# Two-layer cross-attention on eight cores: VectorE's order around the second head's maximum, and the banks of the last pair

## The chip, the cores and the metric

The kernel runs on the 8 cores of one Trainium2 chip, each with its own part of the work and none waiting for another. The metric is the device time of the slowest core in microseconds (us). TensorE does the matrix multiplications, VectorE and ScalarE read its results from PSUM, GpSimd works on SBUF alone, and SyncE issues the DMAs.

## The reference

The input x (4 x 256 rows of 256) first passes one plain attention over a context of 512 rows, and then two cross-attention layers of 16 heads with a head size of 128, each behind a layer norm, and a small MLP at the end. What each layer computes, cut from the reference:

```python
qh = (q_in @ wq + bq).reshape(b, q_len, H, K)
kh = (kv_in @ wk + bk).reshape(b, t, H, K)
vh = (kv_in @ wv + bv).reshape(b, t, H, K)
kh = jnp.concatenate([kh, jnp.broadcast_to(bias_k, (b, 1, H, K))], axis=1)
vh = jnp.concatenate([vh, jnp.broadcast_to(bias_v, (b, 1, H, K))], axis=1)
logits = jnp.einsum("bqhk,bthk->bhqt", qh, kh) / scale
weights = jax.nn.softmax(logits, axis=-1)
ctx = jnp.einsum("bhqt,bthk->bqhk", weights, vh).reshape(b, q_len, H * K)
return ctx @ wo + bo
```

Each core has 128 query rows of one batch entry and that entry's 512 context rows. Everything is fp32. The kernel gets that precision out of TensorE by splitting each operand into a high part (a rounded copy, "hi") and a low part (what the rounding lost, "lo"), and by multiplying hi by lo, hi by hi and lo by hi.

## The kernel before

**Pairs and steps.** A layer's 16 heads are taken as 8 pairs, numbered 1 to 8 in the first layer and 9 to 16 in the second (`LAST` is 16). A layer's loop runs over steps a = 0 to 8 with n = n0 + a. In step a, TensorE makes the scores of pair n + 1, transposes the softmax probabilities of pair n, mixes the context with them, and turns pair n - 1 into its output. ScalarE and VectorE work on the pieces of three pairs at once. Each engine's program is a list written by hand in this loop, so what stands behind what on an engine is the order of the calls in the source, and the engines meet at semaphores.

**Keys or g.** For the first five pairs of a layer the keys are computed and the scores are queries times keys. For the last three pairs there are no keys: TensorE forms g, the queries times the key weights (`q_times_k`, lines 1089 and 1090, a group of four matmuls per head), and the scores are context times g. These three g are formed in steps a = 3, 4 and 5 of each layer (`forms_g`), one step and more ahead of their scores. The two heads of a pair take turns in the same half of the PSUM tensor g_ps. So the second head's four matmuls wait until VectorE has read the first head's result for its low part, `g_parts_lo` (semaphore g_lo), and a wait for q_lo stands between the two:

```python
def q_times_k(n, h=0):
    pe.wait_ge(g_lo, g_heads_through(n, h) - 1)
    pe.wait_ge(q_lo, n + 1)
```

In steps 3 and 4 these four matmuls stand in the middle of the context mix, between its two halves of 12 matmuls (`mix_context`, line 1169, with q_times_k as `between`). In step 5 they stand behind its 24.

**VectorE.** `g_parts_lo` is two instructions: the rest of g against its high part into c_raw (line 737, reads g_ps and ScalarE's gS), then the low part of gS (line 739), which waits for the first. `maximum` (line 751) is the row maximum of a head's 512 scores, and `shift_of` (line 760) turns it into the exponent's bias; it waits for the maximum's result by a semaphore of VectorE's own (`chain`). `mix_first` (line 804), `mix_second` (809) and `mix_lo` (814) add the value biases to the head outputs and make their low part. `sums` (771, 773, 776) normalizes the probabilities, and `probsT_lo` (788) makes the low part of their transpose. In steps 3 to 5 the order is probsT_lo, g_parts_lo of the first head, maximum of the second head of pair n + 1, mix_first, shift_of, mix_second.

**ScalarE.** `exps` (line 499) is the exponent of one head and waits for its shift. Behind the second head's exponent stand, in this order, `mix_hi` (549, the high part mixS that TensorE's `attention_out` waits for), the high part of the second g (487), and the exponents of the bias logits (504). `split_hi` (472) makes the high part of a weight block; GpSimd makes its low part (378) as soon as it is there. `cmix_hi` (537) and VectorE's `cmix_lo` (793) take the mixed context out of PSUM, and `value_biases` (529) reads bcast_ps.

**The last pair.** Pair 16 has its own functions. `last_transposes` (line 1145) transposes the probabilities in four chunks of 128 columns, each into another bank: `last_pT` names them. `last_probsT_hi` (511) and `last_probsT_lo` (782) take them out chunk by chunk, and `last_mix` (1181) writes its two halves into two banks, `last_cmix`. The first chunk uses pT_ps[:, 0], which is also bcast_ps, so the transposes wait until ScalarE's value_biases of pair 15 has read it (v_add_done). Before them TensorE runs one filler matmul into q_bank (line 1270). ScalarE and VectorE take out the mixed context of pair 15 (cmS) ahead of the chunks, and the last mix waits for that (c_lo), since its first half goes to the bank where it lies.

## Time and profile before

| what | us |
|---|---|
| time, median of 2 runs (212.84 and 213.03) | 212.94 |
| time of the profiled execution | 212.93 |
| its span on the slowest core, core 3 | 211.0 |
| spans of the eight cores | 210.3 to 211.0 |
| TensorE matmuls busy | 203.3 |
| TensorE weight loads busy | 182.4 |
| VectorE, ScalarE, GpSimd busy | 166.4, 143.3, 129.6 |

The span is from the first to the last instruction of a core. The profiled execution's time has 1.93 us more than its span. TensorE's granted clock was full in all 40 slices. PE is TensorE's matmuls, PEld its weight loads, of which one stands ahead of every matmul, DVE is VectorE, ACT is ScalarE and POOL is GpSimd. A row with x2 is two instructions in a row, and its duration runs from the first one's start to the last one's end.

### The profile page before, as it was taken

What the parts mean: (1) busy time and instruction counts of PE and PEld (TensorE: products, weight loads), DVE (VectorE), ACT (ScalarE), POOL (GpSimd) and SP (SyncE); (2) the same over time, 40 slices, a digit from 0 to 9 for tenths busy, and PEclk for the clock granted to TensorE, in tenths of its full rate; (3) what the DMA queues carried; (4) which work ended last, traced back from release to release, by engine and by line L of the source; (5) the groups of instructions that cost most, each with busy time, mean ns of one, the idle gap of its engine ahead of it and who ended that gap; (6) DMA issues with size and microseconds to landing.
All of it is one profiled execution on the core that took longest, in us unless ns stands there. A gap on an engine that the chain in (4) does not pass through costs nothing.

```text
span 211.0 us, 5498 instructions; the slowest of 8 cores (210.3 to 211.0 us)
## 1 busy us (share of the span) xinstructions
PE 203.3 (96%) x1370; PEld 182.4 (86%) x1370; DVE 166.4 (79%) x404; ACT 143.3 (68%) x313; POOL 129.6 (61%) x199
## 2 busy tenths in 40 slices
PE   6999999999999999999999999999999999999994
PEld 5877777899899898989887889989999998989884
DVE  1489878889999888898846688999998887984442
ACT  3578378678887776788846366977876767665440
POOL 1029459659979676739881532699896665729200
PEclk9999999999999999999999999999999999999999
DMA  6893779884548654353300058238512071200000
GB/s 108 282 322 92 214 161 354 273 220 119 193 133 173 199 129 134 118 139 116 99 0 3 20 187 267 81 99 189 213 25 102 2 144 57 101 3 0 0 3 25
DMA packets 11756, 26.91 MB, mean 128 GB/s; under 512 B 1456, under 2 KB 6336, under 8 KB 11728
## 3 DMA queue, kind: packets, MB, share of 16 engines
q1 hardware_dynamic: 11728, 26.57, 43.7%
q8 instruction: 13, 0.21, 0.5%
q14 instruction: 15, 0.12, 0.2%
HBM read 26.42 MB, written 0.15 MB: 126 GB/s over the span
## 4 chain that ended last, share of the span: by engine, by line
PE 87%; DVE 4%; ACT 4%; issue 3%; POOL 0%; DVEq 0%; ACTq 0%; POOLq 0%
PE cmix_ps L1169 18%; PE scores_ps L1026 18%; PE q_bank L1026 8%; PE pT_ps L1132 7%; PE pT_ps L1026 6%; PE x_ps L1192 6%; PE g_ps L1026 5%; PE scores_ps L1270 3%; PE cmix_ps L1026 2%; PE x_ps L1026 2%; PE q_bank L1052 2%; PE pT_ps L1152 1%; PE q_bank L1270 1%; PE pT_ps L1398 1%; ACT cT_raw L499 1%
## 5 line engine op out<-in xcount | busy, mean ns | idle before, releaser
L378 POOL TENSOR_TENSOR w_vo_parts<-raw_vo,w_vo_parts 128x256 fp32r<-128x256 f32 x72 | 50.9, 740 | 11.3 <-ACT w_vo_parts L472 11.3
L378 POOL TENSOR_TENSOR w_kq_parts<-raw_kq,w_kq_parts 128x256 fp32r<-128x256 f32 x64 | 47.0, 766 | 17.0 <-ACT w_kq_parts L472 17.0
L1169 PE MATMUL cmix_ps<-probsT,c_parts 128*128 128x256 f32 x360 | 47.5, 285 | 0.0
L1169 PEld LDWEIGHTS cmix_ps<-probsT,c_parts 128*128 128x128 f32 x360 | 44.7, 191 | 0.3 <-issue 0.2
L499 ACT ACTIVATE cT_raw<-scores_ps,softmax_stats 128x512 f32<-128x512 f32 x33 | 22.8, 691 | 12.3 <-DVE softmax_stats L760 11.5
L751 DVE TENSOR_REDUCE softmax_stats<-scores_ps 128x1 f32<-128x512 f32 x33 | 22.3, 681 | 0.2
L392 POOL TENSOR_TENSOR bias_products<-q_rows,pair_rows_sb 128x256 f32<-128x256 f32 x16 | 12.4, 775 | 14.8 <-DVE q_rows L722 14.8
L788 DVE TENSOR_TENSOR probsT<-pT_ps,probsT 128x512 fp32r<-128x512 f32 (+1 forms) x32 | 20.0, 666 | 1.3 <-ACT probsT L520 0.8
L520 ACT ACTIVATE probsT<-pT_ps 128x512 fp32r<-128x512 f32 (+1 forms) x32 | 17.1, 583 | 5.7 <-PE pT_ps L1132 5.2
L776 DVE TENSOR_SCALAR cT_raw<-cT_raw,softmax_stats 128x512 f32<-128x512 f32 x32 | 18.6, 616 | 1.9 <-DVE softmax_stats L773 0.3
L472 ACT ACTIVATE w_vo_parts<-raw_vo 128x1024 fp32r<-128x1024 f32 x18 | 19.0, 1062 | 0.7 <-DMA raw_vo<-weights 0.7
L1026 PE MATMUL scores_ps<-cT_parts,gS 128*128 128x512 f32 x78 | 19.1, 392 | 0.0
L399 POOL TENSOR_SCALAR c_raw<-ones,softmax_stats 128x128 f32<-128x128 f32 x32 | 15.2, 486 | 6.1 <-DVE softmax_stats L773 3.1
L472 ACT ACTIVATE w_kq_parts<-raw_kq 128x1024 fp32r<-128x1024 f32 x17 | 18.1, 1066 | 0.4 <-DMA raw_kq<-weights 0.4
L1132 PE MATMUL pT_ps<-ident,cT_raw 128*128 128x128 f32 x124 | 17.0, 275 | 0.6 <-ACT cT_raw L499 0.3
L1192 PE MATMUL x_ps<-cmS,w_vo_parts 128*128 128x256 f32 (+1 forms) x120 | 17.3, 287 | 0.0
L1026 PEld LDWEIGHTS scores_ps<-cT_parts,gS 128*128 128x128 f32 x78 | 14.1, 188 | 2.8 <-issue 0.2
L1026 PE MATMUL scores_ps<-kS,qS 128*128 128x512 f32 x60 | 16.5, 399 | 0.0
L1132 PEld LDWEIGHTS pT_ps<-ident,cT_raw 128*128 128x128 f32 x124 | 13.9, 141 | 2.6 <-issue 1.8
L1192 PEld LDWEIGHTS x_ps<-cmS,w_vo_parts 128*128 128x128 f32 x120 | 14.9, 190 | 0.6 <-issue 0.5
L481 ACT ACTIVATE qS<-q_bank 128x256 fp32r<-128x256 f32 x17 | 6.6, 386 | 13.1 <-PE q_bank L1052 12.5
L1026 PE MATMUL pT_ps<-w_vo_parts,mixS 128*128 128x256 f32 x90 | 14.4, 295 | 0.7 <-ACT mixS L549 0.7
(197 smaller groups left out, 421.8 us busy)
## 6 DMA issues: line engine op xcount, KB each, us to landing
raw_vo<-weights SPq DMA_DIRECT2D x19, 512.0 KB, 5.1
raw_kq<-weights SPq DMA_DIRECT2D x18, 512.0 KB, 7.1
pair_rows_sb<-query_rows SPq DMA_DIRECT2D x16, 128.0 KB, 4.4
pair_rows_sb<-key_shift_rows SPq DMA_DIRECT2D x16, 128.0 KB, 5.4
raw_kq<-first_weights SPq DMA_DIRECT2D x2, 256.0 KB, 4.5
cT_raw<-cT SPq DMA_DIRECT2D x1, 512.0 KB, 6.7
c_raw<-c_rows SPq DMA_DIRECT2D x1, 512.0 KB, 9.8
pair_rows_sb<-up_bias_row SPq DMA_DIRECT2D x1, 512.0 KB, 5.3
```

What stands on the lines that cost most here:

```text
L378: ins = nc.gpsimd.tensor_tensor(wS[half][:, s, LO, at], raw[half][:, n % RAW_SLOTS, at], wS[half][:, s, HI, at].bitcast(F32), ALU.subtract)
L399: ins = nc.gpsimd.tensor_scalar(spread[:, h], ones[:], eb[:, n % 2, h:h + 1], rz[:, n % 2, h:h + 1], ALU.mult, ALU.mult)
L472: nc.scalar.activation(wS[half][:, n % SLOTS[half], HI], raw[half][:, n % RAW_SLOTS], ACT.Copy).then_inc(w_hi[half], 1)
L499: nc.scalar.activation(probs[:, h], scores_ps[:, h], ACT.Exp, bias=shift[:, n % 2, h:h + 1], scale=SCALE if n else SCALE0, accum_out=z[:, ...
L520: nc.scalar.activation(probsT[:, HI, chunks, heads], pT_ps[:, chunks, heads], ACT.Copy).then_inc(t_hi, 1)
L751: max_marks[n, h] = mark(nc.vector.reduce_max(mx[:, n % 2, h:h + 1], scores_ps[:, h], AX_X))
L776: nc.vector.tensor_scalar(probs[:, h], probs[:, h], rz[:, s, h:h + 1], None, ALU.mult).then_inc(probs_ready, 1)
L788: nc.vector.tensor_tensor(probsT[:, LO, chunks, heads], pT_ps[:, chunks, heads], probsT[:, HI, chunks, heads].bitcast(F32), ALU.subtract). ...
L1026: ins = nc.tensor.matmul(out, lhsT(parts[0]), rhs(parts[1]), start=(i == 0 and not begun), stop=(i == len(passes) - 1 and not open_end))
L1132: ins = nc.tensor.transpose(pT_ps[:, c, h], probs[:, h, c * P:(c + 1) * P], ident[:])
L1169: ins = nc.tensor.matmul(cmix_ps[:, j], cS[:, s, c, j * P:(j + 1) * P], probsT[:, part, c], start=(c == 0 and (part, s) == (HI, LO)), stop ...
L1192: ins = nc.tensor.matmul(*lhs, start=(i == 0 and lhs is wide), stop=(i == len(terms) - 1 and lhs is wide))
```

## The change

Three edits. The first: in steps 3 to 5 of each layer, VectorE takes the second head's maximum and its shift ahead of the two instructions for the low part of the first head's g. In the steps that form no g the order stays. The second: the banks of the last pair's four chunks are turned, so that the bank with the bias terms comes third; only from the third chunk on do the transposes wait for v_add_done. The halves of the last mix change banks, so that only its second half goes to pair 15's bank and waits for c_lo. The third: ScalarE and VectorE take out pair 15's mixed context behind the last pair's four chunks instead of ahead of them.

```diff
-        last_pT = (pT_ps[:, 0], scores_ps[:, 1, 0:2 * QN].rearrange("p (h q) -> p h q", h=2), qT_bank, pT_ps[:, 2])
-        last_cmix = (cmix_ps[:, 0], g_ps[:, 0])
+        last_pT = (scores_ps[:, 1, 0:2 * QN].rearrange("p (h q) -> p h q", h=2), qT_bank, pT_ps[:, 0], pT_ps[:, 2])
+        last_cmix = (g_ps[:, 0], cmix_ps[:, 0])
...
-                    if n == LAST:
-                        cmix_hi(n - 1)
...
-                    if a < PAIRS:
-                        probsT_hi(n) if n < LAST else last_probsT_hi()
+                    if n == LAST:
+                        last_probsT_hi()
+                        cmix_hi(n - 1)
+                    elif a < PAIRS:
+                        probsT_hi(n)
...
-                    if 1 <= a and n - 1 < LAST:
+                    if 1 <= a and n < LAST:
                         cmix_lo(n - 1)
...
                             last_probsT_lo(c)
+                        cmix_lo(n - 1)
...
-                    if a + 2 < PAIRS and not has_keys(n + 2):
-                        g_parts_lo(n + 2, 0)
+                    forms_g = a + 2 < PAIRS and not has_keys(n + 2)
                     if a < PAIRS - 2:
                         maximum(n + 1, 1)
+                    if forms_g:
+                        shift_of(n + 1, 1)
+                        g_parts_lo(n + 2, 0)
...
-                    if a < PAIRS - 2:
+                    if a < PAIRS - 2 and not forms_g:
                         shift_of(n + 1, 1)
...
             def last_transposes():
                 pe.wait_ge(t_lo, 2 * LAST)
-                pe.wait_ge(v_add_done, LAST - 1)
                 for c in range(TC):
+                    if c == TC // 2:
+                        pe.wait_ge(v_add_done, LAST - 1)
...
             def last_mix():
-                pe.wait_ge(c_lo, LAST - 1)
                 for j in range(DC):
+                    if j:
+                        pe.wait_ge(c_lo, LAST - 1)
```

VectorE in step 3 of the first layer, before; probsT is the transposed probabilities, gS the parts of g, c_raw a scratch (here the rest of g, and at line 804 the sum of mix_first), and softmax_stats the maxima and shifts:

```order
L788 TENSOR_TENSOR probsT<-pT_ps,probsT 128x512 x2
L737 TENSOR_TENSOR c_raw<-g_ps,gS 128x256
L739 TENSOR_TENSOR gS<-g_ps,c_raw 128x2x128
L751 TENSOR_REDUCE softmax_stats<-scores_ps 128x1
L804 TENSOR_TENSOR c_raw<-x_ps,c_raw 128x256
L760 TENSOR_SCALAR softmax_stats<-softmax_stats 128x1
L809 TENSOR_TENSOR x_ps<-x_ps,c_raw 128x2x128
```

The same place in the changed program, whose lines from here on are numbered one higher:

```order
L789 TENSOR_TENSOR probsT<-pT_ps,probsT 128x512 x2
L752 TENSOR_REDUCE softmax_stats<-scores_ps 128x1
L761 TENSOR_SCALAR softmax_stats<-softmax_stats 128x1
L738 TENSOR_TENSOR c_raw<-g_ps,gS 128x256
L740 TENSOR_TENSOR gS<-g_ps,c_raw 128x2x128
L805 TENSOR_TENSOR c_raw<-x_ps,c_raw 128x256
L810 TENSOR_TENSOR x_ps<-x_ps,c_raw 128x2x128
```

The maximum and the shift have moved up past the two instructions of g, and the shift now stands right behind the maximum whose result it waits for. The same stands in steps 4 and 5 and in the second layer, six places in all.

VectorE at the last pair, before; cmS is pair 15's mixed context, and the kS written from cmix_ps and g_ps holds the last pair's:

```order
L776 TENSOR_SCALAR cT_raw<-cT_raw,softmax_stats 128x512 x2
L819 TENSOR_TENSOR x<-pT_ps,x 128x256
L793 TENSOR_TENSOR cmS<-cmix_ps,cmS 128x512
L782 TENSOR_TENSOR probsT<-pT_ps,probsT 128x256
L782 TENSOR_TENSOR probsT<-scores_ps,probsT 128x256
L782 TENSOR_TENSOR probsT<-q_bank,probsT 128x256
L782 TENSOR_TENSOR probsT<-pT_ps,probsT 128x256
L798 TENSOR_TENSOR kS<-cmix_ps,kS 128x256
```

The same place in the changed program:

```order
L777 TENSOR_SCALAR cT_raw<-cT_raw,softmax_stats 128x512 x2
L820 TENSOR_TENSOR x<-pT_ps,x 128x256
L783 TENSOR_TENSOR probsT<-scores_ps,probsT 128x256
L783 TENSOR_TENSOR probsT<-q_bank,probsT 128x256
L783 TENSOR_TENSOR probsT<-pT_ps,probsT 128x256 x2
L794 TENSOR_TENSOR cmS<-cmix_ps,cmS 128x512
L799 TENSOR_TENSOR kS<-g_ps,kS 128x256
```

The low part of cmS now stands behind the four low parts of the chunks.

TensorE at the last pair, before; c_parts is the context and cT_raw the probabilities:

```order
L1270 MATMUL q_bank<-cT_parts 128x512
L1145 MATMUL pT_ps<-ident,cT_raw 128x128 x2
L1145 MATMUL scores_ps<-ident,cT_raw 128x128 x2
L1145 MATMUL q_bank<-ident,cT_raw 128x128 x2
L1145 MATMUL pT_ps<-ident,cT_raw 128x128 x2
L1181 MATMUL cmix_ps<-probsT,c_parts 128x256 x12
L1181 MATMUL g_ps<-probsT,c_parts 128x256 x12
```

The same place in the changed program:

```order
L1276 MATMUL q_bank<-cT_parts 128x512
L1150 MATMUL scores_ps<-ident,cT_raw 128x128 x2
L1150 MATMUL q_bank<-ident,cT_raw 128x128 x2
L1150 MATMUL pT_ps<-ident,cT_raw 128x128 x4
L1187 MATMUL g_ps<-probsT,c_parts 128x256 x12
L1187 MATMUL cmix_ps<-probsT,c_parts 128x256 x12
```

The instructions are the same; the banks have changed places, and with them the point where each wait stands.

## Rows read from the trace of the kernel before

**Rows 1.** The page: busy time, share of the span and instructions of each engine.

```profile
PE 203.3 (96%) x1370; PEld 182.4 (86%) x1370; DVE 166.4 (79%) x404; ACT 143.3 (68%) x313; POOL 129.6 (61%) x199
```

**Rows 2.** The waits of TensorE: us in total, times, longest us.

```profile
PE pT_ps L1026 <- ACT mixS L549: 0.7, 2, 0.3
```

**Rows 3.** Timeline, step 3, first layer: start us, us, engine line what [idle before].

```profile
64.83 1.27 DVE L788 TENSOR_TENSOR probsT<-pT_ps,probsT 128x512 fp32r<-128x512 f32 x2
...
66.16 0.42 DVE L737 TENSOR_TENSOR c_raw<-g_ps,gS 128x256 f32<-128x256 f32 x1
...
66.69 0.42 DVE L739 TENSOR_TENSOR gS<-g_ps,c_raw 128x256 fp32r<-128x256 f32 x1
67.03 0.68 DVE L751 TENSOR_REDUCE softmax_stats<-scores_ps 128x1 f32<-128x512 f32 x1
...
67.50 0.19 PEld L1089 LDWEIGHTS g_ps<-qS,w_kq_parts 128*128 128x128 f32 x1
...
67.96 0.20 DVE L760 TENSOR_SCALAR softmax_stats<-softmax_stats 128x1 f32<-128x1 f32 x1
...
68.15 0.43 DVE L809 TENSOR_TENSOR x_ps<-x_ps,c_raw 128x256 f32<-128x256 f32 x1
```

**Rows 4.** Timeline, step 4 of the first layer.

```profile
74.80 1.29 DVE L788 TENSOR_TENSOR probsT<-pT_ps,probsT 128x512 fp32r<-128x512 f32 x2
...
77.69 0.19 PEld L1089 LDWEIGHTS g_ps<-qS,w_kq_parts 128*128 128x128 f32 x1
```

**Rows 5.** Timeline, step 5 of the first layer.

```profile
85.00 1.29 DVE L788 TENSOR_TENSOR probsT<-pT_ps,probsT 128x512 fp32r<-128x512 f32 x2
...
86.34 1.05 ACT L472 ACTIVATE w_vo_parts<-raw_vo 128x1024 fp32r<-128x1024 f32 x1
...
88.61 0.19 PEld L1089 LDWEIGHTS g_ps<-qS,w_kq_parts 128*128 128x128 f32 x1
88.65 0.69 ACT L499 ACTIVATE cT_raw<-scores_ps,softmax_stats 128x512 f32<-128x512 f32 x1 [1.25 <-DVE softmax_stats L760]
...
89.10 0.20 PEld L1152 LDWEIGHTS pT_ps<-ident,c_raw 128*128 128x128 f32 x2
...
89.33 0.41 ACT L549 ACTIVATE mixS<-c_raw 128x256 fp32r<-128x256 f32 x1
89.64 0.37 ACT L487 ACTIVATE gS<-g_ps 128x256 fp32r<-128x256 f32 x1
89.85 0.83 PEld L1026 LDWEIGHTS pT_ps<-w_vo_parts,mixS 128*128 128x128 f32 x6 [0.55 <-issue]
...
90.18 0.42 DVE L737 TENSOR_TENSOR c_raw<-g_ps,gS 128x256 f32<-128x256 f32 x1
```

**Rows 6.** Timeline, step 6 of the first layer, and of the second (184.07).

```profile
97.24 2.84 POOL L378 TENSOR_TENSOR w_vo_parts<-raw_vo,w_vo_parts 128x256 fp32r<-128x256 f32 x4
...
98.64 2.12 DVE L776 TENSOR_SCALAR cT_raw<-cT_raw,softmax_stats 128x512 f32<-128x512 f32 x2
...
184.07 1.73 PEld L1169 LDWEIGHTS cmix_ps<-probsT,c_parts 128*128 128x128 f32 x14 [0.19 <-issue]
```

**Rows 7.** Timeline, the last pair, step 7 of the second layer.

```profile
186.04 0.88 DVE L776 TENSOR_SCALAR cT_raw<-cT_raw,softmax_stats 128x512 f32<-128x512 f32 x2
...
187.36 0.27 PEld L1145 LDWEIGHTS pT_ps<-ident,cT_raw 128*128 128x128 f32 x2 [0.50 <-issue]
...
187.73 0.69 DVE L793 TENSOR_TENSOR cmS<-cmix_ps,cmS 128x512 fp32r<-128x512 f32 x1 [0.25 <-ACT cmS L537]
...
187.92 0.39 ACT L511 ACTIVATE probsT<-pT_ps 128x256 fp32r<-128x256 f32 x1 [0.29 <-PE pT_ps L1145]
...
188.41 0.42 DVE L782 TENSOR_TENSOR probsT<-pT_ps,probsT 128x256 fp32r<-128x256 f32 x1
...
188.65 1.50 PEld L1181 LDWEIGHTS cmix_ps<-probsT,c_parts 128*128 128x128 f32 x12 [0.41 <-issue]
...
190.07 0.31 PEld L1181 LDWEIGHTS g_ps<-probsT,c_parts 128*128 128x128 f32 x2
```

## The prediction

> **What bounds the kernel now.** I read the page's busy shares first. TensorE's matmuls cover 203.3 of 211.0 us, and no other engine is above 79% [rows 1]. So a step of another engine costs something only where TensorE waits for it, and a gain is one of TensorE's few waits removed. The second view was the list of TensorE's waits. In the three steps that form g it shows one kind only: attention_out waits for mixS, twice, 0.7 us in all, once per layer in step 5 [rows 2]. In steps 3 and 4 TensorE waits for nothing. The third view was the timeline of those steps. The reader should see how near to a wait TensorE already is there: its first weight load for the second head's g starts at 67.50, and VectorE's low part of the first head, which it waits for, ends at 66.69 + 0.42 = 67.11 [rows 3]. Last I read the timeline of the last pair, where TensorE waits twice: 0.50 us ahead of the transposes and 0.41 us ahead of the mix [rows 7].
>
> **How handovers are read.** A VectorE instruction that waits for nothing starts 0.08 us before the end of the one ahead (67.03 against 67.11). One that waits for the result of the one ahead starts 0.11 after its end (66.16 + 0.42 = 66.58, then 66.69) [rows 3]. From VectorE to TensorE it is 0.23 us where two waits stand ahead of the load: 187.73 + 0.69 = 188.42, then 188.65 [rows 7]. The second head's g has two waits too, g_lo and q_lo. Behind a single wait I take half, 0.11 us. So the room left today is 67.50 - 67.11 - 0.23 = 0.16 us.
>
> **Part 1, steps 3 and 4.** No instruction is added; the maximum (0.68) and the shift (0.20) go ahead of g's low part. What the trace does not show is a shift right behind its maximum. I take 0.11 from the maximum's end to the shift's start, as between g's two instructions, and 0.16 from the shift's start to the next one. The rows show 0.19 for that (67.96 to 68.15), with a wait between, so 0.16 is a little less. In step 3 probsT_lo ends at 64.83 + 1.27 = 66.10. Then: maximum 66.02 to 66.70, shift at 66.81, rest of g 66.97 to 67.39, low part 67.50 to 67.92, TensorE's load at 68.15. It stood at 67.50, so TensorE stalls about 0.64. In step 4 probsT_lo ends at 74.80 + 1.29 = 76.09, which puts the load at 78.13 against 77.69 [rows 4], 0.44. The difference is that VectorE sat idle in step 4 ahead of g, and the maximum fills that.
>
> Queued behind this wait on TensorE are the four g matmuls, the second half of the context mix, the spread transposes, attention_out and the scores, all work without slack. So I count the stall in full. Queued on VectorE behind the shift's new wait are g's two instructions and mix_first; the latter moves from 67.63 to about 67.84, and its reader mix_hi is no later, since the exponent ahead of it on ScalarE comes over 1 us earlier. That earlier exponent buys nothing in steps 3 and 4, where TensorE does not wait for mixS. The second layer has the same two pictures, with the same distances to 0.02 us. Sum: 2 x (0.64 + 0.44) = +2.16.
> Bounds: with the shift starting 0.08 before the maximum's end and g 0.12 behind it, each stall is 0.23 smaller (0.41 and 0.21, sum 1.2); with 0.19 and 0.11, each is 0.03 larger (sum 2.3). I take 2.16, nearest to the rows.
>
> A rule of the Trainium skill speaks to the 0.11: VectorE: DVE Perf Modes, section The DRAIN you can't avoid, says that chaining VectorE instructions through a semaphore costs nothing extra over leaving it out. The rows of this case differ: 0.11 after the end with the wait, 0.08 before it without [rows 3], so 0.19 for each. By that rule the four stalls would be about 0.19 smaller each and the total 213.9; it is the second rival below.
>
> **Part 1, step 5.** Here the second g stands behind all 24 mix matmuls, so its load at 88.61 has room: probsT_lo ends at 85.00 + 1.29 = 86.29, the low part by the same steps at 88.11, plus 0.23 is 88.34. No new stall. The exponent waited 1.25 us for the shift [rows 5]. Now the shift starts at 87.00 and ends at 87.20, ScalarE's weight split ends at 86.34 + 1.05 = 87.39, and the exponent starts at about 87.3. Next is mix_hi, which also needs mix_first: that starts where it did, at 88.03, and ends at 88.45. So mixS comes at 88.55 to 88.96 instead of 89.33 to 89.74. TensorE is done with the loads of the spread transposes at 89.10 + 0.20 = 89.30, so the idle 0.55 ahead of 89.85 goes. What is late next? ScalarE's second g follows TensorE's last g matmul (about 89.3) and starts at about 89.41 instead of 89.64, 0.23 earlier. VectorE's part of it (90.18) moves by 0.30 [rows 5], and everything behind moves by these two amounts and not by 0.55. In step 6 of the first layer VectorE's scaling of the probabilities took 2.12 us for two instructions, against 0.88 elsewhere; its first one ended with GpSimd's run at 97.24 + 2.84 = 100.08 [rows 6, 7]. That run hangs on ScalarE's splits, so TensorE's next transposes, which wait for the scaling, gain 0.23. In the second layer the mix of step 6 already waits 0.19 for VectorE's low part [rows 6]; it gains VectorE's 0.30. Sum: -0.53. Bounds: 0 and 2 x 0.55 = -1.10.
>
> **Parts 2 and 3, the last pair.** The transposes no longer wait for the bias terms, but for the probabilities: 186.04 + 0.88 = 186.92, plus 0.11 is 187.03 for the second head's load. In before that load came at about 187.49 (the pair's end, 187.36 + 0.27, less one load of 0.14) and ScalarE's first chunk at 187.92 [rows 7]; now at 187.47, 0.45 earlier. VectorE's low part of it goes from 188.41 to 187.96. The four low parts follow at 0.33 each (188.41, then 188.75 and so on) and end at 189.38. Only then comes the low part of pair 15's context, 0.69 long: 189.30 to 189.99. The second half of the mix now waits for it and loads at 190.10. It loaded at 190.07 [rows 7]. The first half starts 0.6 earlier and the gain is lost in front of the second: +0.05. Behind that wait stand the second half, the spread transposes and both head outputs. Bounds: -0.45 if the second half were not held (the last low part at 189.38 plus 0.11 and one more matmul of 0.12 put it at 189.61), +0.3 if the chunks come slower. ScalarE's splits move by about 0.1 and feed the MLP's weights, which GpSimd has ready microseconds early.
>
> **Sum.** 2.16 - 0.53 + 0.05 = +1.68 on the profiled execution's 212.93 (span 211.0 and 1.93 around it) is 214.6 us. The median before is 212.94, so the two references agree.
>
> **Rivals.** (1) Not slower. The low part of g is late by less than the room, or the stall is given back, because something behind it on TensorE waited anyway. It decides at the four loads (67.50 and its like): up to a slip of 0.16 us nothing is lost. For it speaks that everything else has slack; against it, that a 0.68 us instruction cannot be put ahead of a chain with 0.16 to spare, and that TensorE shows no wait until 89.85. Time: 212.93 - 0.53 = 212.4, or 211.4 with the full 1.10 and the last pair's 0.45. (2) VectorE's wait for its own result costs nothing extra: 4 x 0.19 = 0.76 less, 213.9. Against it stand the rows above. (3) Slower still: VectorE's scaling, moved against GpSimd's runs by a few tenths, meets one of them in more steps, as at 98.64, 1.24 us longer each time [rows 6]; about half would reach TensorE, since the scores hide the rest. Two such meetings make 214.6 + 1.2 = 215.8. Against it: in steps 3 to 5 GpSimd's weight runs end well ahead of the scaling. That the change does not do what it says is excluded by the order of instructions.
>
> **How the numbers follow.** Forecast 0.70, not slower 0.13, no cost of the wait 0.09, meetings with GpSimd 0.08. The range takes in the forecast's bounds (212.93 + 1.2 - 1.10 - 0.45 = 212.6 to 212.93 + 2.3 + 0.3 = 215.5) and most of rival 1: 212.4 to 215.5. Two per cent is 4.3 us, about what a measurement of this kernel can tell from no change; none of the cases gets there, so within 2% has 0.97, faster 0.01, slower 0.02.
>
> **What would show it.** In the changed profile TensorE should wait for gS in steps 3 and 4 of both layers, four times, 0.4 to 0.65 each. The wait for mixS in step 5 should be gone, and the exponent's idle 1.25 too. The wait ahead of the last transposes should shrink, that ahead of the last mix too, and a new one of about 0.5 should stand between its halves. The forecast is wrong if the second g's first load is not late in steps 3 and 4, or if step 6 starts its mix 0.55 earlier and keeps it.

## The result, and the profile after

The change made the kernel slower by half a per cent: a median of 214.34 us over 43 runs, against 213.13 us over 42 runs of the kernel before on the same chips, a ratio of 1.0049 with the interval [1.0036, 1.0062]. The forecast was 214.6 us. Two per cent would be 4.3 us, so by that measure the two kernels are the same. The ratio leaves out three runs of the changed kernel in which some cores ran slower (218.8 to 232.7 us), while the medians count them.

The profiled execution took 214.4 us, its slowest core (core 5) 212.6 us. The timelines below are of core 3, as those of before, with a span of 211.5 us. The busy line of the page after (core 5) answers to [rows 1]:

```profile
PE 203.6 (96%) x1370; PEld 182.7 (86%) x1370; DVE 166.5 (78%) x404; ACT 144.5 (68%) x313; POOL 129.9 (61%) x199
```

The instructions are the same in number and nearly so in busy time. So what was lost is waiting, and it must stand in TensorE's waits. Two of those on core 3, with the total in us, the number of times and the longest:

```profile
PE g_ps L1093 <- DVE gS L740: 0.7, 2, 0.4
...
PE cmix_ps L1187 <- DVE cmS L794: 0.2, 1, 0.2
```

The wait for mixS of [rows 2] is gone. From step 3 of the first layer on, these two kinds are the only ones, and both are for a low part of VectorE's. The view counts the wait for gS twice; the weight loads below show it in all four places. The timeline of step 3 of the first layer, VectorE and the loads of g, answers to [rows 3]:

```profile
64.39 1.27 DVE L789 TENSOR_TENSOR probsT<-pT_ps,probsT 128x512 fp32r<-128x512 f32 x2
65.59 0.68 DVE L752 TENSOR_REDUCE softmax_stats<-scores_ps 128x1 f32<-128x512 f32 x1
66.37 0.21 DVE L761 TENSOR_SCALAR softmax_stats<-softmax_stats 128x1 f32<-128x1 f32 x1
66.50 0.42 DVE L738 TENSOR_TENSOR c_raw<-g_ps,gS 128x256 f32<-128x256 f32 x1
67.02 0.42 DVE L740 TENSOR_TENSOR gS<-g_ps,c_raw 128x256 fp32r<-128x256 f32 x1
...
67.67 0.19 PEld L1093 LDWEIGHTS g_ps<-qS,w_kq_parts 128*128 128x128 f32 x1 [0.53 <-issue]
```

The shift starts at 66.37, 0.10 after the maximum's end (65.59 + 0.68 = 66.27), and the rest of g follows 0.13 behind the shift's start. The low part ends at 67.44, and TensorE's load comes 0.23 later, now after 0.53 us of idleness. Step 4, which answers to [rows 4], and the second layer show the same:

```profile
78.24 0.19 PEld L1093 LDWEIGHTS g_ps<-qS,w_kq_parts 128*128 128x128 f32 x1 [0.32 <-issue]
...
155.30 0.19 PEld L1093 LDWEIGHTS g_ps<-qS,w_kq_parts 128*128 128x128 f32 x1 [0.53 <-issue]
...
165.88 0.19 PEld L1093 LDWEIGHTS g_ps<-qS,w_kq_parts 128*128 128x128 f32 x1 [0.32 <-issue]
```

Step 5 answers to [rows 5]. This stretch lies 0.53 us later than before (probsT_lo starts at 85.53 instead of 85.00):

```profile
87.83 0.69 ACT L499 ACTIVATE cT_raw<-scores_ps,softmax_stats 128x512 f32<-128x512 f32 x1
...
89.02 0.42 ACT L549 ACTIVATE mixS<-c_raw 128x256 fp32r<-128x256 f32 x1 [0.41 <-DVE c_raw L805]
...
89.14 0.19 PEld L1093 LDWEIGHTS g_ps<-qS,w_kq_parts 128*128 128x128 f32 x1
...
89.63 0.20 PEld L1157 LDWEIGHTS pT_ps<-ident,c_raw 128*128 128x128 f32 x2
...
89.80 0.77 PEld L1030 LDWEIGHTS pT_ps<-w_vo_parts,mixS 128*128 128x128 f32 x6
...
89.94 0.39 ACT L487 ACTIVATE gS<-g_ps 128x256 fp32r<-128x256 f32 x1 [0.50 <-PE g_ps L1094]
```

The exponent's idle 1.25 us is gone and attention_out's loads follow at once. The high part of the second g stands at 89.94 - 0.53 = 89.41, as forecast.

Step 6 of the first layer answers to [rows 6]:

```profile
96.65 1.73 PEld L1174 LDWEIGHTS cmix_ps<-probsT,c_parts 128*128 128x128 f32 x14 [0.30 <-issue]
...
97.55 3.21 POOL L378 TENSOR_TENSOR w_vo_parts<-raw_vo,w_vo_parts 128x256 fp32r<-128x256 f32 x4
...
98.62 1.54 DVE L777 TENSOR_SCALAR cT_raw<-cT_raw,softmax_stats 128x512 f32<-128x512 f32 x2
```

The mix now waits 0.30 for VectorE's low part of the probabilities, which takes back part of step 5's gain. VectorE's scaling takes 1.54 us instead of 2.12, and GpSimd's run 3.21 instead of 2.84: who waits for whom has changed. None of this was forecast for the first layer.

The last pair, which answers to [rows 7]; everything here lies 0.42 us later than before (the filler's load at 187.09 instead of 186.67):

```profile
187.23 0.37 PEld L1150 LDWEIGHTS scores_ps<-ident,cT_raw 128*128 128x128 f32 x2
...
187.92 0.39 ACT L511 ACTIVATE probsT<-scores_ps 128x256 fp32r<-128x256 f32 x1 [0.36 <-PE scores_ps L1150]
...
188.42 1.71 PEld L1187 LDWEIGHTS g_ps<-probsT,c_parts 128*128 128x128 f32 x12 [0.18 <-issue]
...
189.08 0.74 DVE L783 TENSOR_TENSOR probsT<-pT_ps,probsT 128x256 fp32r<-128x256 f32 x2
...
189.75 0.68 DVE L794 TENSOR_TENSOR cmS<-cmix_ps,cmS 128x512 fp32r<-128x512 f32 x1
...
190.54 1.49 PEld L1187 LDWEIGHTS cmix_ps<-probsT,c_parts 128*128 128x128 f32 x12 [0.41 <-issue]
```

The mix starts earlier, and ahead of its second half TensorE's weight loads then stand idle for 0.41 us until the low part of pair 15's context (189.75 + 0.68 = 190.43) has ended.

**A ledger.** A half per cent is too little to be traced to its places by total times. But within one execution nearly every distance in time between two of TensorE's weight loads is the same on all eight cores to 0.01 or 0.03 us, so the time can be followed by such distances. The medians over the eight cores, in us:

| from one weight load to another | before | after | kernels that also show the value of after |
|---|---|---|---|
| step 3, first g to second g | 2.59 | 3.20 | order in all six places; order in steps 3 and 4 |
| step 4, first g to second g | 2.62 | 3.01 | the same two |
| step 5, second g to attention_out | 1.23 | 0.66 | order in all six places; order in step 5 |
| step 5, attention_out to the scores | 0.76 | 0.70 | the same two |
| step 6, first layer, mix to spread transposes | 2.92 | 3.28 | the same two |
| step 6, second layer, 1st to 11th load of the mix | 1.44 | 1.80 | the same two |
| step 7, first layer, first transpose to second | 0.40 | 0.23 | the same two |
| step 7, first layer, second transpose to head outputs | 0.93 | 0.76 | the same two |
| last pair, filler to the mix's second half | 3.39 | 3.45 | last pair's edits alone |
| last pair, filler to head outputs of pair 16 | 6.24 | 6.28 | last pair's edits alone (6.27) |

The distances in between are alike to 0.02, but for two. From the second g of step 3 to the first g of step 4 it is 7.63 before and 7.56 after in the second layer. From the head outputs of step 7 in the first layer to the first g of step 3 in the second it is 50.50 and 50.58; this stands in the mix of step 7, whose 11th load comes 1.29 us behind its first instead of 1.20. The sums of after less before: first layer +0.61 + 0.39 - 0.57 - 0.06 + 0.36 - 0.34 = +0.39, with small rests +0.36; between the layers +0.08; second layer +0.61 - 0.07 + 0.39 - 0.57 - 0.06 + 0.36, with small rests +0.64; last pair +0.04. Together that is +1.12. Measured in one piece, from the first g load of step 3 in the first layer to the last instruction, the median over the cores is 145.88 us before and 147.01 after: +1.13, 0.53% of 213, which lies in the measured interval. The slowest cores' spans differ by more (1.6 us), since the stretch ahead of that load, which no edit touches, differs by some tenths of a us, at times by 1 to 3, from core to core and from run to run. The medians also hide that before the change cores 3 and 7 take 146.12 and 146.18 us, 0.2 to 0.4 more than the others; the wait behind it is told below.

### The profile page after: what moved, and what is told of

Its sections match the earlier page's. It is cut to its first block, busy times and chain, and to the rows that moved or that the text cites. A ratio compares the mean times of both kernels' runs of the same rounds, so it can differ in the third digit from the quotient of the medians.

```text
span 212.6 us, 5498 instructions; the slowest of 8 cores (211.1 to 212.6 us)
## 1 busy us (share of the span) xinstructions
PE 203.6 (96%) x1370; PEld 182.7 (86%) x1370; DVE 166.5 (78%) x404; ACT 144.5 (68%) x313; POOL 129.9 (61%) x199
## 4 chain that ended last, share of the span: by engine, by line
PE 75%; DVE 10%; issue 5%; DMA 4%; ACT 3%; SPq 1%; DVEq 0%; POOL 0%; ACTq 0%; POOLq 0%
PE cmix_ps L1174 17%; PE scores_ps L1030 17%; PE pT_ps L1136 6%; PE x_ps L1198 6%; PE q_bank L1030 6%; PE pT_ps L1030 5%; PE g_ps L1030 4%; DMA cT_raw<-cT 4%; PE cmix_ps L1030 2%; PE g_ps L1093 2%; DVE softmax_stats L752 1%; PE pT_ps L1157 1%; PE q_bank L1276 1%; PE q_bank L1056 1%; PE pT_ps L1404 1%
## 5 line engine op out<-in xcount | busy, mean ns | idle before, releaser
L378 POOL TENSOR_TENSOR w_vo_parts<-raw_vo,w_vo_parts 128x256 fp32r<-128x256 f32 x72 | 51.2, 743 | 11.6 <-ACT w_vo_parts L472 11.6
L378 POOL TENSOR_TENSOR w_kq_parts<-raw_kq,w_kq_parts 128x256 fp32r<-128x256 f32 x64 | 47.0, 765 | 17.3 <-ACT w_kq_parts L472 17.3
L1174 PE MATMUL cmix_ps<-probsT,c_parts 128*128 128x256 f32 x360 | 48.0, 285 | 0.3
L777 DVE TENSOR_SCALAR cT_raw<-cT_raw,softmax_stats 128x512 f32<-128x512 f32 x32 | 18.4, 611 | 1.9 <-DVE softmax_stats L774 0.3
L1030 PE MATMUL q_bank<-w_kq_parts,xT_parts 128*128 128x256 f32 x96 | 14.8, 288 | 0.1
```

The costliest lines, as they stand in the source:

```text
L378: ins = nc.gpsimd.tensor_tensor(wS[half][:, s, LO, at], raw[half][:, n % RAW_SLOTS, at], wS[half][:, s, HI, at].bitcast(F32), ALU.subtract)
L777: nc.vector.tensor_scalar(probs[:, h], probs[:, h], rz[:, s, h:h + 1], None, ALU.mult).then_inc(probs_ready, 1)
L1030: ins = nc.tensor.matmul(out, lhsT(parts[0]), rhs(parts[1]), start=(i == 0 and not begun), stop=(i == len(passes) - 1 and not open_end))
L1174: ins = nc.tensor.matmul(cmix_ps[:, j], cS[:, s, c, j * P:(j + 1) * P], probsT[:, part, c], start=(c == 0 and (part, s) == (HI, LO)), stop ...
```

## The experiments

Each kernel was timed against the kernel before on the same chip. The first four part the change.

**The order alone, the last pair alone.** The order in all six places, with the last pair as before:

```diff
-                    if a + 2 < PAIRS and not has_keys(n + 2):
+                    early = a + 2 < PAIRS and not has_keys(n + 2) and True
+                    if a + 2 < PAIRS and not has_keys(n + 2) and not early:
                         g_parts_lo(n + 2, 0)
                     if a < PAIRS - 2:
                         maximum(n + 1, 1)
+                    if early:
+                        shift_of(n + 1, 1)
+                        g_parts_lo(n + 2, 0)
...
-                    if a < PAIRS - 2:
+                    if a < PAIRS - 2 and not early:
                         shift_of(n + 1, 1)
```

> VectorE's new order in all six places, the last pair as before. Theory A (the low part of g is late for TensorE in steps 3 and 4; the last pair gives nothing): as the full change, +1.0 us, ratio 1.005 (1.003 to 1.007), and TensorE goes from the first g to the second in 3.20 us in step 3 and 3.01 in step 4 instead of 2.60 and 2.62. Theory B (the loss sits in the last pair, where the second half of the mix now waits, and the new order costs nothing): ratio 1.000.

Measured, as the ratio to the kernel before with its interval: 1.0052 [1.0021, 1.0082]. The other kernel has the second and the third edit of the change, and VectorE's order as before.

> The last pair's banks, its waits and the late take-out of pair 15's context as in the change, VectorE's order in steps 3 to 5 as before. Theory A: +0.05 us, ratio 1.000: the transposes start about 0.5 us earlier and the second half of the mix waits about 0.6 us for the low part of pair 15's context, so that it starts where it did. Theory B: +1.0 us, ratio 1.005.

Measured: 0.9981 [0.9954, 1.0008]; by the loads +0.04 us in the last pair and nothing elsewhere. The order is the whole loss, and the last pair's edits move waits and hardly move the end.

**The order in steps 3 and 4 alone, and in step 5 alone.** As above with

```diff
+                    early = a + 2 < PAIRS and not has_keys(n + 2) and a + 3 < PAIRS
```

and with

```diff
+                    early = a + 2 < PAIRS and not has_keys(n + 2) and a + 3 == PAIRS
```

> VectorE's new order in steps 3 and 4 of both layers alone, step 5 and the last pair as before. Theory A: four stalls of TensorE, 2 x (0.60 + 0.39) less a few hundredths, +1.9 us, ratio 1.009 (1.008 to 1.010): clearly slower than the full change. Theory C (the stall is given back where TensorE waits anyway): under +1.0, ratio below 1.005, and step 5's wait for mixS is shorter than 0.55.

Measured: 1.0078 [1.0051, 1.0105]. The stalls are 0.61 and 0.39 in each layer, 2.00 us together. The second layer has 0.07 back behind step 3, some 0.02 goes at each of a few other places, and 1.83 us reach the end.

> VectorE's new order in step 5 of both layers alone. Theory A: no stall, the wait for mixS goes (0.57 + 0.06 per layer), 0.36 of it comes back in step 6 ahead of the low part of the transposed probabilities, and in the first layer the next transposes wait less for the scaling: -0.3 us in the second layer, -0.3 to -0.6 in the first, -0.6 to -0.9 in all, ratio 0.996 to 0.997. Theory of the prediction for the first layer (the scaling waits for the end of GpSimd's whole run): -0.23 there, -0.5 in all, ratio 0.9975.

Measured: 0.994 [0.9912, 0.9968]. The loads show -0.61 us in the first layer and -0.26 in the second, with 0.08 given back between them; -0.81 us reach the end, where the prediction had -0.53. So the gain in step 5 is real and larger than forecast, and the loss of steps 3 and 4 covers it.

**What the wait for the own result costs.** In steps 3 and 4 the maximum alone goes ahead of g; the shift stays where it was, so nothing waits right behind the maximum:

```diff
-                    if a + 2 < PAIRS and not has_keys(n + 2):
+                    early = a + 2 < PAIRS and not has_keys(n + 2) and a + 3 < PAIRS
+                    if a + 2 < PAIRS and not has_keys(n + 2) and not early:
                         g_parts_lo(n + 2, 0)
                     if a < PAIRS - 2:
                         maximum(n + 1, 1)
+                    if early:
+                        g_parts_lo(n + 2, 0)
```

In step 5 the order stays as before.

> In steps 3 and 4 of both layers the second head's maximum alone goes ahead of g's low part, the shift stays where it was; step 5 and the last pair as before. By the handovers of the changed kernel (0.10 from the maximum's end to the shift, 0.13 from the shift's start to g) the low part of g comes 0.23 + 0.08 = 0.31 us earlier than with both ahead, so TensorE goes from the first g to the second in 2.89 in step 3 and 2.70 in step 4, +0.75 us in all, ratio 1.0035. The theory that a wait for VectorE's own result costs nothing extra: taking the shift and its wait away from there gives back only the shift's place of 0.13, so 3.07 and 2.88, ratio 1.007.

Measured: 1.0026 [1.0008, 1.0043]. The load of the second g comes 2.88 us behind the first's in step 3 and 2.69 in step 4, against 3.20 and 3.01 with the shift. VectorE in step 3, with TensorE's load:

```profile
64.82 1.27 DVE L788 TENSOR_TENSOR probsT<-pT_ps,probsT 128x512 fp32r<-128x512 f32 x2
66.01 0.67 DVE L751 TENSOR_REDUCE softmax_stats<-scores_ps 128x1 f32<-128x512 f32 x1
66.61 0.41 DVE L737 TENSOR_TENSOR c_raw<-g_ps,gS 128x256 f32<-128x256 f32 x1
67.12 0.42 DVE L739 TENSOR_TENSOR gS<-g_ps,c_raw 128x256 fp32r<-128x256 f32 x1
...
67.77 0.19 PEld L1092 LDWEIGHTS g_ps<-qS,w_kq_parts 128*128 128x128 f32 x1 [0.21 <-issue]
```

With no wait the next instruction starts 0.07 before the maximum's end (66.61 against 66.68). With the wait it started 0.10 after. So the shift costs 0.32 us there: 0.17 or 0.18 is the wait for the own result, and the rest is what the shift itself takes until the next start (0.13 in step 3 of the changed kernel). That it is not the small shape of the shift shows in the kernel before: there mix_first stands between the two, the maximum has ended 0.25 us earlier, and the same shift starts 0.08 ahead of the end of mix_first (67.63 + 0.41 = 68.04, shift at 67.96). The rival that the wait is free had asked for 3.07 and 2.88.

**Who waits for whom, VectorE or GpSimd.** In step 6 of the first layer VectorE's scaling (L776 before, L777 after) and GpSimd's weight subtractions (L378) hold each other up. The two scaling instructions of pair 8 one by one, shortest, median and longest in ns, before on core 3 and after on core 3:

```profile
L776 DVE TENSOR_SCALAR cT_raw<-cT_raw,softmax_stats x2: 474/1100/1725, 98.6 to 100.3; 128x512 f32<-128x512 f32 x2
```

```profile
L777 DVE TENSOR_SCALAR cT_raw<-cT_raw,softmax_stats x2: 659/809/959, 98.6 to 99.2; 128x512 f32<-128x512 f32 x2
```

Before, the first of them starts within 0.04 us of one of GpSimd's four subtractions, on all eight cores. It then waits that one out (1.02 to 1.07 us, six cores) or also the next, the run's last (1.73 and 1.72, cores 3 and 7). After, it starts 0.36 us into one, waits for its end only (0.65 to 0.67 on all eight), and GpSimd's next two take 0.93 us each, where on core 3 they took 0.75. The test leaves VectorE's order as before and only delays GpSimd's run by one small instruction, which writes a new scratch tile `filler` of 128 x 256:

```diff
+                    if l == 0 and a == PAIRS - 2:
+                        nc.gpsimd.memset(filler[:], 0.0)
                     if a:
                         split_lo(n - 1 + AHEAD[1], 1)
```

> The kernel before with one more GpSimd instruction, a memset of a scratch tile of 128 x 256, ahead of its four subtractions for w_vo in step 6 of the first layer; it adds work and takes none out. Theory L (VectorE's scaling waits for the GpSimd instruction that is running, and where it asks at the moment one starts it may lose to the next as well): GpSimd's run moves 0.2 to 0.5 us later, the scaling asks inside a subtraction and takes 0.5 to 0.95 us instead of 1.03 or 1.73 on every core, and TensorE's load spacing ahead of the next head outputs shrinks by up to 0.34: ratio 0.998 to 1.000. Theory of the prediction (it waits for the end of the run): the scaling gets 0.2 to 0.5 us longer and TensorE later.

Measured: 0.9972 [0.9957, 0.9986]. The first scaling instruction takes 0.56 to 0.63 us on seven cores, and 1.99 on core 2. On core 3, the two scaling instructions and GpSimd's run with the memset:

```profile
L780 DVE TENSOR_SCALAR cT_raw<-cT_raw,softmax_stats x2: 586/770/954, 98.6 to 99.1; 128x512 f32<-128x512 f32 x2
```

```profile
97.22 0.32 POOL L441 MEMSET filler<- 128x256 f32 x1
97.49 3.19 POOL L380 TENSOR_TENSOR w_vo_parts<-raw_vo,w_vo_parts 128x256 fp32r<-128x256 f32 x4
```

TensorE's distances in step 7 are 0.23 and 0.76 on all cores but core 2, as after, so the 0.34 us come from this meeting alone, with no edit of VectorE's, and the 0.08 between the layers (50.59 here) goes with them. Had the scaling waited for the end of GpSimd's whole run on every core, TensorE would have been later. On core 2, which had the long wait, it is: from the first g load to the end that core takes 146.08 us, against 145.38 in the median. But the kernel is 0.5 us faster, and the loads show where the other 0.28 is: behind the last weight load. In the semaphore records, GpSimd's two last instructions, with which the program ends, stand 0.37 us apart in the kernel before, on all eight cores, and 0.09 in this one. The next kernel has the same memset in the second layer, where no scaling meets GpSimd.

```diff
+                    if l == 1 and a == PAIRS - 2:
+                        nc.gpsimd.memset(filler[:], 0.0)
```

> The kernel before with the same extra memset of GpSimd as in the kernel with the shifted run, but in step 6 of the second layer, where VectorE's scaling meets no GpSimd instruction. Theory: the 0.34 us at step 7 of the first layer belongs to the shifted run, so TensorE's two transpose loads stay 0.40 apart and the second one 0.93 ahead of the head outputs; the 0.28 us at the program's end (GpSimd's last handshake 0.09 us instead of 0.37) belongs to one more instruction in GpSimd's program wherever it stands, so it comes here too: ratio about 0.9987. Rival: both gains belong to the shifted run, so both are absent here: ratio 1.000.

Measured: 0.9984 [0.9967, 1.0002], an interval that by itself tells it from neither. The loads do: 0.40 and 0.93 in step 7, as before, and 0.29 less between the last weight load and the end, with GpSimd's last two instructions 0.09 apart. The two gains are separate.

**The last pair.** The late take-out could be what loses its gain. In this kernel the banks and waits are turned as in the change, but pair 15's context is taken out first, as before.

> The banks of the last pair and its waits as in the change, but pair 15's context is taken out of PSUM ahead of the chunks, as before; VectorE's order in steps 3 to 5 as before. If the second half of the mix is held by VectorE's five instructions one behind the other, whatever their order, then here the last chunk's low part comes last, at about 189.75 where the kernel before has 189.83, and the second half loads 0.05 to 0.1 us earlier than before: ratio 0.9995. If it was the late take-out alone that lost the gain, the second half comes 0.45 us earlier: ratio 0.998.

Measured: 1.0000 [0.9984, 1.0016]. From the filler to the second half it is 3.32 us, 0.07 less than before and 0.13 less than with the late take-out. The first half starts some 0.6 us earlier than before in both kernels. So the late take-out costs 0.13 of that, and the rest is lost inside the first half: from its first load to the second half's it takes 1.97 us here and 1.42 before. TensorE's loads of this kernel, core 3:

```profile
187.61 2.03 PEld L1183 LDWEIGHTS g_ps<-probsT,c_parts 128*128 128x128 f32 x12 [0.20 <-issue]
189.58 1.49 PEld L1183 LDWEIGHTS cmix_ps<-probsT,c_parts 128*128 128x128 f32 x12
```

The first half's 12 loads spread over 2.03 us where the second's take 1.49: the first half ends with the low parts of the chunks and waits for VectorE there, mostly. That suggests an order in which TensorE does the high-part matmuls of both halves first, which need no low part, and the low-part ones last. It is joined here with the order of step 5, the one that gained, and with the turned banks and the early take-out of the kernel just shown, against which the lines stand here.

```diff
-                for j in range(DC):
-                    if j:
-                        pe.wait_ge(c_lo, LAST - 1)
-                    for part, ready, context_parts in ((HI, t_hi, (LO, HI)), (LO, t_lo, (HI,))):
+                for part, ready, context_parts in ((HI, t_hi, (LO, HI)), (LO, t_lo, (HI,))):
+                    for j in range(DC):
+                        if j and part == HI:
+                            pe.wait_ge(c_lo, LAST - 1)
...
-                    ins.then_inc(c_done, 1)
+                        if part == LO:
+                            ins.then_inc(c_done, 1)
```

> VectorE's new order in step 5 alone, the last pair's banks and waits as in the change, pair 15's context taken out ahead of the chunks, and the last mix in another order: the matmuls with the high part of the probabilities for both halves first (8 and 8), then those with the low part (4 and 4). The low parts are then wanted about 1 us later and hold nothing. Expected from step 5: -0.9 us on the profile's spacings (-1.3 measured). From the last pair: the spread transposes load 0.55 us earlier, of which 0.45 is left at the last pair's head outputs, since the parts of its context are taken out one behind the other. In all -1.3 to -1.7 us, ratio 0.992 to 0.994. If the last pair gives nothing: 0.994 to 0.996.

Measured: 0.9931 [0.9906, 0.9956], 211.51 us. The last pair's loads, core 3:

```profile
186.64 1.12 PEld L1187 LDWEIGHTS g_ps<-probsT,c_parts 128*128 128x128 f32 x8 [0.20 <-issue]
187.70 1.03 PEld L1187 LDWEIGHTS cmix_ps<-probsT,c_parts 128*128 128x128 f32 x8
188.65 0.55 PEld L1187 LDWEIGHTS g_ps<-probsT,c_parts 128*128 128x128 f32 x4
189.13 0.55 PEld L1187 LDWEIGHTS cmix_ps<-probsT,c_parts 128*128 128x128 f32 x4
```

All 24 loads stand without a gap from 186.64 on. From the filler to the head outputs of pair 16 it is 5.72 us instead of 6.24: 0.52 less, all of which reaches the end (23.83 instead of 24.35 from the filler to the last instruction). With the -0.81 of step 5 that is -1.33 us; from the first g load to the end it reads -1.27. Last, the same with the memset in the second layer.

> The kernel with VectorE's new order in step 5 only, the turned banks and the last mix with its high parts first, plus the memset in step 6 of the second layer. Theory: the end handshake falls from 0.37 to 0.09 us and nothing else moves: ratio about 0.993 - 0.0013 = 0.992. Rival: the memset changes nothing at the end, ratio 0.993.

Measured: 0.992 [0.9889, 0.9951], 211.3 us. From the first g load to the end it reads -1.60. The kernels with and without the memset are not told apart by their ratios, only by the 0.29 us at the end. Either of the two is faster than the kernel before, by 0.7 and 0.8 per cent with intervals below 1, and so also than the changed one, which is slower than before.

All of them, each with the distance from its first g load of step 3 to its last instruction, less that of before (145.88), as the median over the cores:

| kernel | us | that over 213 | measured |
|---|---|---|---|
| the change | +1.13 | 1.0053 | 1.0049 [1.0036, 1.0062] |
| order alone | +1.06 | 1.0050 | 1.0052 [1.0021, 1.0082] |
| last pair alone | +0.03 | 1.0001 | 0.9981 [0.9954, 1.0008] |
| order, steps 3 and 4 | +1.83 | 1.0086 | 1.0078 [1.0051, 1.0105] |
| order, step 5 | -0.81 | 0.9962 | 0.9940 [0.9912, 0.9968] |
| maximum alone, steps 3 and 4 | +0.58 | 1.0027 | 1.0026 [1.0008, 1.0043] |
| memset, first layer | -0.50 | 0.9977 | 0.9972 [0.9957, 0.9986] |
| memset, second layer | -0.30 | 0.9986 | 0.9984 [0.9967, 1.0002] |
| last pair, context out first | -0.06 | 0.9997 | 1.0000 [0.9984, 1.0016] |
| step 5, high parts first | -1.27 | 0.9940 | 0.9931 [0.9906, 0.9956] |
| the same and the memset | -1.60 | 0.9925 | 0.9920 [0.9889, 0.9951] |

Every ratio in the third column lies within the interval measured for its kernel.

## Why the forecast held, and where it missed

**Steps 3 and 4.** Forecast +2.16 us, measured +2.00, of which 1.83 reach the end. The mechanism is as told: the second g's first load is late in four places, by 0.61 and 0.39 instead of 0.64 and 0.44 (the rows show 0.53 and 0.32 idle, since a load that need not wait starts a little before the one ahead has ended). The term a little too large is the step from the shift's start to the next one, taken as 0.16 and measured as 0.13. The room of 0.16 us and the handover of 0.23 hold to 0.02. Of these stalls almost nothing is given back in the first layer (0.02 in a place); in the second 0.07 comes back ahead of step 4. The prediction counted them in full.

**Step 5.** This is the term that missed: forecast -0.53 (0.23 in the first layer and 0.30 in the second), measured -0.79 (0.61 and 0.26, less the 0.08 between the layers). What came out as told: TensorE's idle 0.55 goes (0.57), ScalarE's high part of g comes 0.23 earlier, and in the second layer the mix of step 6 gives all but VectorE's share back. In the first layer the mix of step 6 does the same, where the prediction had no wait, and this leaves 0.57 + 0.06 - 0.36 = 0.27. That it is near the 0.23 forecast there is chance. The other 0.34 is a step of the prediction that was wrong: "TensorE's next transposes, which wait for the scaling, gain 0.23", because the scaling's first instruction was taken to wait until GpSimd's whole run had ended. On core 3 it did: there the first instruction ended at 100.36, 0.28 behind the run's end at 100.08. On core 0 of the same execution it ended at 99.51, 0.28 behind the end of the run's third instruction, with GpSimd still busy, and so it was on six cores of eight. What the change did was to move the two against each other. GpSimd's run follows ScalarE's weight splits, which gained 0.2 us in step 5. The scaling follows the transposes of step 6 by way of the exponents and mixS, and these gained all of the 0.55. So the scaling asks 0.33 us earlier as seen from GpSimd's run: 98.62 - 97.55 = 1.07 us behind its start, where it was 98.64 - 97.24 = 1.40, two whole instructions of 0.70. It no longer meets a start. The memset, which moves the two against each other without the change, saves the same 0.34 us. On cores 3 and 7, where the long wait goes as well, step 7's first transposes come another 0.21 to 0.23 us earlier. Of the 0.34, 0.08 is given back before the second layer's step 3.

The Trainium skill, SBUF — State Buffer, section Who interferes with whom, says that VectorE in a mode that uses two ports and GpSimd share a pair of ports under an exclusive lock, held for the whole instruction by whichever issued first. The trace agrees with it where one is clearly first (0.66 us for VectorE, and 0.93 for GpSimd's next ones, with 0.37 us added to its run on core 3), but for the three cases told in the last section. Where both start together, VectorE was the one to wait in every case here, by one instruction or by two, also where its own record starts 0.05 us ahead.

**The last pair.** Forecast +0.05, measured +0.04, with each step where it was put: the transposes 0.55 earlier from the filler (0.14 instead of 0.69; the forecast had 0.45 for the chunk itself, and 187.92 - 0.42 = 187.50 stands against 187.92, 0.42 earlier), and the second half held by the low part of pair 15's context.

**The sum and the rivals.** +1.68 was forecast and +1.13 came, by the loads. Of the 0.55 between them 0.16 is the stalls' size, 0.07 what the second layer has back ahead of step 4, 0.26 the scaling in the first layer (0.34 less 0.08), and 0.06 small rests. The first rival, not slower, is out: the whole interval lies above 1, and the four loads are late. The second, a free wait for the own result, is out by the kernel with the maximum alone and by 0.10 after the end against 0.07 before it. The Trainium skill, VectorE: DVE Perf Modes, section The DRAIN you can't avoid, found that in a row of eight copies the semaphores cost nothing extra; here the measurement decides, and it is 0.17 us. Its sum of 1.68 - 0.76 = +0.92 is nearer to +1.13 than the forecast's, but for another reason. The third, more meetings with GpSimd, is out as well: the meeting that there was became cheaper. The forecast time is 0.3 us from the median because the whole change is small; of the change itself a third did not come, and the two terms that were off, the stalls and step 5, erred the same way.

## What to carry to other kernels

Before an instruction is moved ahead of a chain, look how long TensorE has until it needs the chain's end. Here it had 0.16 us in steps 3 and 4 and 0.9 in step 5 (load at 88.61, low part's end at 87.50, handover of 0.23), and the same edit lost in the first and gained in the last, so such an order is set step by step. A wait that only moves is found by the distances between fixed weight loads, which are mostly steady to 0.01 to 0.03 us where the total time is not. And where a late operand only feeds some of a group's matmuls, put the others of both groups first.

## What was not expected of the hardware

A memset of 0.32 us added to GpSimd's program takes 0.28 us off its end, wherever it stands: GpSimd's last two instructions are 0.09 us apart instead of 0.37 (0.39 in the two kernels that change the last pair alone), on all eight cores of all three kernels that have it. The cause is open: these kernels have one more instruction in GpSimd's program and one more tile, and no run parts the two.

Whether the scaling, when it starts together with one of GpSimd's instructions, takes about 1.03 us or 1.73 differs from core to core in the same kernel, and between kernels that do not differ up to there (cores 3 and 7 before; cores 1, 2 and 4 in the last pair's kernel). On core 3 with the last pair's edits alone it reads:

```profile
L776 DVE TENSOR_SCALAR cT_raw<-cT_raw,softmax_stats x2: 962/998/1033, 98.0 to 99.0; 128x512 f32<-128x512 f32 x2
```

Three times it took longer still, though it started 0.35 to 0.44 us into an instruction: 1.99 us on core 2 with the memset, 2.06 on core 4 in the kernel with the high parts first, and 2.05 on core 6 in the same with the memset. All the profiled executions together, twelve kernels on eight cores, show one pattern. The first scaling instruction ends 0.28 or 0.29 us behind the end of one of GpSimd's: 84 times of the one that was running or starting, and 12 times of the last of the run of four. In 9 of the 12 the last was also the next one; the other three are those just named, and in none of them did the scaling get in between. So a scaling that misses its first chance may have to wait until the run is over, which is what the prediction had taken for the rule. Why it is one or the other is not explained. The trace of one core is too little for such a wait: the prediction rested on the rarer and worse of the two cases.
